# A new merged order of all steps in an eight-core vision-transformer kernel, without its eight extra matmuls

**Profiler page.** How to read it: one execution, slowest core, us unless ns; L and a number is a source line. 1 busy time by engine, 2 the same in 40 slices (tenths; PEclk the granted TensorE clock), 3 DMA queues, 4 the chain that set the end, 5 groups by cost and what they waited for, 6 DMA issues and landing times.

```text
span 262.4 us, 7353 instructions; the slowest of 8 cores (261.3 to 262.4 us)
## 1 busy us (share of the span) xinstructions
PE 250.2 (95%) x2794; PEld 202.2 (77%) x2794; DVE 207.8 (79%) x516; ACT 192.9 (73%) x335; POOL 64.3 (24%) x54
## 2 busy tenths in 40 slices
PE   7899999999999999999999999999999899999894
PEld 5699987788899768867687767687666676869894
DVE  6369857786786999699899998879879777796852
ACT  1016479897778968989988999894799999927510
POOL 9012321203830640007603149001300001204000
PEclk9999999999999999999999999999999999999999
DMA  5996666833468428055000550027100100001011
GB/s 129 267 309 192 184 167 157 223 109 89 119 202 239 128 49 233 5 143 142 3 1 4 142 141 5 1 46 187 52 3 3 48 3 0 2 2 46 0 50 46
DMA packets 11920, 25.41 MB, mean 97 GB/s; under 512 B 3175, under 2 KB 6510, under 8 KB 11886
## 3 DMA queue, kind: packets, MB, share of 16 engines
q1 hardware_dynamic: 11022, 24.33, 34.1%
q10 hardware_dynamic: 864, 0.61, 1.1%
HBM read 9.02 MB, written 1.22 MB: 39 GB/s over the span
## 4 chain that ended last, share of the span: by engine, by line
PE 43%; DVE 23%; ACT 15%; issue 7%; DMA 6%; SPq 3%; POOL 1%; ACTq 0%; DVEq 0%
PE psum L739 25%; ACT probs L1172 6%; PE psum L957 4%; DVE neg_max L1383 4%; PE psum L915 4%; DMA hid_rest<-in_x 3%; PE psum L1053 3%; ACT xn L1137 2%; DMA k_st_b<-qk_lo 2%; ACT hid L1197 2%; DVE qk_lo L1376 2%; PE psum L900 2%; PE psum L989 1%; PE psum L766 1%; DVE xT L1368 1%
## 5 line engine op out<-in xcount | busy, mean ns | idle before, releaser
L1172 ACT ACTIVATE probs<-psum 99x792 f32<-99x792 f32 x96 | 73.7, 832 | 9.2 <-PE psum L739 8.9
L1383 DVE TENSOR_REDUCE neg_max<-psum 99x4 f32<-99x788 f32 x48 | 45.0, 971 | 3.5 <-PE psum L739 3.2
L1225 POOL TENSOR_TENSOR rstd_b<-ve_b,neg_half 99x8 f32<-99x8 f32 (+1 forms) x8 | 10.7, 1337 | 126.2 <-DVE ve_b L1334 126.2
L1197 ACT ACTIVATE hid<-psum,bias_fc 128x396 f32<-128x396 f32 x48 | 26.1, 587 | 14.2 <-PE psum L739 13.4
L739 PE MATMUL psum<-probs,vt_a 99*32 99x198 f32 (+1 forms) x384 | 19.9, 335 | 0.3 <-ACT probs L1172 0.3
L739 PE MATMUL psum<-probs,vt_b 99*32 99x198 f32 (+1 forms) x384 | 19.4, 334 | 0.0
L1376 DVE SCALAR_TENSOR_TENSOR qk_lo<-psum,q_scale,qk_hi 128x396 fp32r<-128x396 f32 x24 | 14.1, 625 | 6.1 <-ACT qk_hi L1151 6.1
L739 PE MATMUL psum<-q_st_b,k_st_b 64*99 64x198 f32 x192 | 17.1, 278 | 1.2 <-issue 0.5
L739 PE MATMUL psum<-k_st_b,q_st_b 63*99 63x198 f32 x192 | 16.3, 273 | 1.2 <-DVE neg_max L1383 0.5
L739 PEld LDWEIGHTS psum<-q_st_b,k_st_b 64*99 64x99 f32 x192 | 11.5, 161 | 7.6 <-issue 4.0
L957 PE MATMUL psum<-w_fc_l,img_high 128*99 128x192 f32 x120 | 16.9, 255 | 0.1
(11 more groups left out here) (152 smaller groups left out, 585.6 us busy)
## 6 DMA issues: line engine op xcount, KB each, us to landing
img<-in_x SPq DMA_DIRECT2D x12, 297.0 KB, 5.1
q_st_a<-qk_hi SPq DMA_DIRECT2D x16, 148.5 KB, 2.8
k_st_a<-qk_hi SPq DMA_DIRECT2D x16, 148.5 KB, 2.9
q_st_b<-qk_hi SPq DMA_DIRECT2D x16, 148.5 KB, 2.8
k_st_b<-qk_hi SPq DMA_DIRECT2D x16, 148.5 KB, 2.9
q_st_a<-qk_lo SPq DMA_DIRECT2D x8, 148.5 KB, 3.0
k_st_a<-qk_lo SPq DMA_DIRECT2D x8, 148.5 KB, 3.3
q_st_b<-qk_lo SPq DMA_DIRECT2D x8, 148.5 KB, 2.8
```

The lines of the kernel that those rows point to most:

```text
L1172: nc.scalar.activation(probs[0:T, 2 * (w % GROUPS) + n % 2, :, :], psum[0:T, t:t + 2, 0:TP], func, bias=bias)\
L1197: ins = nc.scalar.activation(hid[:, k, :], psum[:, t, 0:TP], ACT.Gelu, bias=bias_fc1[:, n % 6:n % 6 + 1])
L1225: nc.gpsimd.tensor_tensor(rstd[k][:, first:2, :], ve[k][:, first:2, :], neg_half[:, 4 * first:8].rearrange("p (a b) -> p a b", b=4), ALU.p ...
L1383: nc.vector.tensor_reduce(dst, src, AX.X, ALU.max, negate=True).then_inc(sem[f"bank_read{t}"], 1)
```

**Starting point.**

| | before |
|---|---|
| time, median of 3 (lowest to highest), us | 264.15 (264.09 to 288.27) |
| profiled execution: time, us | 264.26 |
| its span on the slowest core, us | 262.4 |
| spans of the 8 cores, us | 261.3 to 262.4 |
| PE busy | 250.2 us, 95% |
| DVE busy | 207.8 us, 79% |
| ACT busy | 192.9 us, 73% |
| POOL busy | 64.3 us, 24% |
| mean granted TensorE clock of a core | 0.997 to 1.000 |

**Task.**

```python
h = tokens(x, W, b, class_token, pos_embed)          # (64, 197, 192): 196 patches of 768, and a class token
# layer a: 12 heads of 16
q, k, v = split(layernorm(h) @ w_qkv_a); qk = (q * SCALE) @ k.T
attn = 1 + qk + qk**2 / 2; attn = attn / attn.sum(-1)
h = h + (attn @ v) @ w_proj_a + b_proj_a
# layer b, on y = layernorm(h); h is added again at the end
n = ln(y) * g1 + b1                                   # other g, b for the two halves of the batch
a = softmax(q(n) @ k(n).T * scale) @ v(n) @ w_proj_b + b_proj_b
# first half of the batch: a as it is. second half ("small"): sum over i of gumbel[i] * a,
# with the first 12, 6, 4 heads and the first 192, 96, 64 channels kept
y2 = y + a
m = gelu((ln(y2) * g2 + b2) @ w_fc1 + b_fc1) @ w_fc2 + b_fc2     # 768 hidden; in the small half again three masked ones
h = h + y2 + m
```

**Change tried.** The merged order is replaced as a whole; each engine still runs the same steps, in another order, and the banks of PSUM follow the new order. In it TensorE changes its tiling (the array used whole, in rows of 64 or in columns of 32) 159 times in place of 147. FILL and FILL_HELD are emptied, so three matmuls ahead of step (1, a, tok, 2), three ahead of (2, b, max, 8) and two ahead of (3, b, score, 2) are gone.

```diff
--- before.py
+++ after.py
@@ -23,8 +23,8 @@
 STREAMED = 3
 WARM = 2
 GROUPS = 3
-FILL = {(1, "a", "tok", 2): 3, (2, "b", "max", 8): 3}
-FILL_HELD = {(3, "b", "score", 2): (0, 2)}
+FILL = {}
+FILL_HELD = {}
 BACKS = 4
 KEEP_CH = [D, D // 2, D // 3]
 KEEP_HEADS = [HEADS, HEADS // 2, HEADS // 3]
@@ -372,14 +372,14 @@
 
 
 MERGE = """
-Q2 S R A Q2 R S2 A5 T A R2 A S Q R E S E2 A2 R T S E A2 Q A S A2 E2 T A2 E2 I3 E2 I2 A3 I S A E3 R A2 B A2 B2 Q A2 E B A
-R A I E R B2 I B2 Q B E A2 I2 A2 T E3 I A2 E2 I2 A T A3 E2 F2 E3 A2 M3 I F2 E2 R E M2 I M A F S F S F3 A I M I M E4 A4 M
-E M E A3 I3 E2 I3 J2 E2 J I D I E J D3 M3 I2 J A J M I D2 I E D M J3 A D A I2 A3 I M I D3 E M I E C3 A D A I E A2 E2 A I
-R M E M C3 M2 I A N I2 A3 N E M C M N H C2 H M2 A I A I H2 M A E A E2 M H A2 N M H M N E H N E N E H E N2 H2 E I A M I
-A3 E2 G E2 G2 H A H M A M2 I2 E I M2 R A G3 A E3 I M2 E A M G2 I M G A L2 A2 I M L2 I A2 L2 I A2 E A L2 E I2 E I L I2 E
-L2 M2 L M K3 I A I4 M3 E2 K A K M K I2 E2 A I2 E K E A2 K2 M P2 M2 I E A P2 A2 P2 A3 M I A I A5 P2 M A3 M E M3 E I E O2
-A O M2 P A2 M P M I E P2 O2 I E3 M O E I E5 I E I E I E M3 E M E O3 E2 I M2 E M E M E3 M2 E I E4 I2 E M2 E2 M I3 E I3 M
-E M I7 M3 I4 M5 I M3 I M11
+Q2 S R A Q2 R S2 A3 Q A S A T A R S E R E2 Q A R A S3 A R T E2 Q T E A3 E A R I4 E A E2 I R2 T I Q A6 E3 A2 B A2 B A E B
+R A B A2 B I B3 E I E B I2 E A E3 A3 I E2 I A2 E F3 E3 A4 T F E3 I A F A F I2 F3 I2 E3 A2 M2 I3 E A4 E2 M3 I2 M I J2 I2
+J M E2 S D I D J3 I M D A D M2 A2 E I D E A M I D M2 A2 E D E S J3 D A M A I2 A M2 D3 E2 C2 A2 I2 C M A2 D I E A I E2 M2
+C M2 R C A2 N C E N A M A N I2 M H2 C3 I E H M H E H M E M2 I H N A E M H M I2 N2 H2 N E N2 E H E A2 E H E M I A I G3 H
+E2 M I E2 M2 A2 E I2 M I A2 E A2 M G E3 A G A R G M G2 I G L2 A L A I M A3 L M2 I A2 L I E A4 L E I L I E2 I2 M L M K L2
+I E2 K2 L2 M2 E I E I M I3 A M3 E A K E K2 A2 I3 A I A K2 A K E2 P2 A2 M P A I A2 P A3 M A3 M2 A E2 I A2 M2 I A2 M P M
+P2 E3 I P2 E2 I E M I E2 P E P O P M E M O M2 E I M I E O3 E O M3 I E M I E I2 O E O2 E4 M3 E3 M E3 M2 E I2 E2 M2 E I3 E
+M I2 M E M I5 M I3 M2 I4 M5 I M13 I M
 """
 
 
```

**Effect.** The kernel now needs 0.67% less time.

The new kernel takes 263.33 us, the one before 264.5 us (medians of 20 runs each, 1.2 us apart). The ratio is 0.9933, with a 95% interval of 0.9915 to 0.9951, which is 1.8 us, or 0.7%, less. The ratios here leave out the runs in which cores of a die take some per cent longer at a lower granted clock, and so are not exactly the quotients of the medians. The prediction had 263.0 us in a range of 259.5 to 268.5.

What follows compares the result with a forecast made beforehand. TensorE was taken to bound the kernel, busy 250.2 of 262.4 us. Removing 2.5 us of matmuls and adding 1.1 us of tiling changes, waits unchanged, gave 264.15 - 1.4, or 262.8 us; predicted 263.0 us, range 259.5 to 268.5.

Steps and rivals of the forecast that it cites:

- the eight extra matmuls take 2.5 us off the bounding engine: On TensorE, the three removed groups of extra matmuls take 0.83, 0.94 and 0.70 us, 2.5 us together.
- 12 more changes of tiling cost 1.1 us: On TensorE, 12 added changes, priced from slowest like matmuls taking 0.08 to 0.10 us over the median: 1.1 us.
- the new order waits as long as the old: TensorE's waits in the middle stay at 4.8 us; called the uncertain term, some 2 us either way.
- both ends are alike: First loads and the last pair's last 14 steps stand alike in both orders, only pair 2's output one step from the end.
- The rival, that the clock falls once the extra matmuls are gone: New waits leave TensorE looking idle; clock falls to 1.2 GHz for a while, 272 us; slower by over 2%: chance 0.17.

**Why the total was right and its terms were not.**

The time fell by 1.8 us by the ratio (0.9933, 0.9915 to 0.9951) and by 1.2 us by the medians (264.5 to 263.33 us), and 1.4 us had been forecast. The sum came out well, but its terms did not. That was luck: one term was too large, one too small, and a third, put at nothing, was the largest of all.

The main cause is the new order itself. With eight extra matmuls put back ahead of the same three steps, the new order still took 263.33 us against 264.76, ratio 0.9939 (0.9916 to 0.9963): 1.6 us by the order alone. The prediction had counted the order as a loss of 1.1 us by its 12 more changes of tiling, with TensorE's waits as long as before. On an undisturbed core it costs more in changes of tiling than that, some 2.7 us, and has some 4.9 us less of waits, most of them too short to show as idle time.

- **That the eight extra matmuls take 2.5 us off the bounding engine.** This term was too large. In the old order, leaving out the five in the middle gave 1.0 us (ratio 0.9961, 0.9946 to 0.9975), and leaving out all eight no more (0.9974, 0.9949 to 0.9998). The first three, 0.83 us, stood in a wait of TensorE at 19 us for the next image's parts: without them that stretch is idle, and the next group starts no earlier. The five take 1.64 us on the timeline and push what follows back by 1.50 us (0.87 at 164 us, 0.63 at 196), but without them the next scores wait 0.46 and 0.28 us longer for ScalarE and VectorE, which leaves 0.8 us; on undisturbed cores the whole stretch from the first group behind the first two images to the last transposes of normalized rows is 0.8 us shorter (220.06 to 219.24 us). In the new order the middle core gains 0.8 us by their absence (260.5 to 259.7 us), but the slowest core's time shows none of it (263.33 us with all eight, 263.43 with the first three, 263.33 with none). The step that failed here was to take an engine's busy time as time on its critical path without looking at what it stood in front of.

- **That 12 more changes of tiling cost 1.1 us.** The sign was right and the price too small. The same matmuls, once in two runs of one shape and once with 14 more changes between 64-row halves and the whole array, took 1.82 and 4.22 us: 0.17 us a change, or 2.0 us for 12. The rows had shown a matmul behind a change as 0.08 to 0.10 us longer. They don't show that the matmuls behind it also start later: in a run they start 0.09 us apart, and one that stands alone between two changes takes 0.26 us from start to start. The Trainium skill, page "TensorEngine Tiling (Array Packing)", section "Key Properties", states that switching the tiling mode drains TensorE; the trace agrees in that a change costs time, 0.26 us in place of 0.09, but it doesn't show the array empty, as the first matmul behind a change starts 0.18 us after the last one before it, which is listed with 0.25 us.

- **That the new order waits as long as the old.** This was the step that missed most. Over that same stretch the old order without extra matmuls needs 219.2 us on an undisturbed core, the new order 217.0. TensorE changes tiling 161 times in the old order and 177 times in the new (165 before the extra matmuls went; the difference of 12 is the one the change names). At 0.17 us each, 16 more are 2.7 us, so all else must have fallen by 2.2 + 2.7 = 4.9 us. Visible idle time accounts for 1.7 us of it (5.36 to 3.65 us): the waits for row maxima fell from 1.3 to 0.6 us, and waits of 0.4 us for normalized rows and for hidden parts went away. The other 3.2 us are an inference from those terms, and no row shows them as idle. They would be waits shorter than a matmul's own 0.25 us, during which the engine still counts as busy with the one before. The rows say where most of them lay. The 576 matmuls of scores and maxima stand in 60 groups in the old order and in 65 in the new; from each group's start to what follows they take 45.3 and 42.3 us, of which 2.7 and 1.5 us are idle times of over 0.15 us. Without those they still took 1.8 us less, with five more groups, which at 0.17 us each makes some 2.6 us of the 3.2. The price itself comes out much the same in the kernel's own rows: an estimate that fits the time between two changes as a sum over its matmuls and one price per kind of change gives 0.13 to 0.17 us a change, 2.5 us for the 16. Which steps hid which of these waits stays open.

- **That both ends are alike.** Nearly: the last 18.0 us of TensorE's work are the same in both, but the new order makes and stores pair 2's output right ahead of the last one. From TensorE's last matmul to the end it needs 3.8 to 4.1 us in place of 3.5. With that output alone put back to its early place the end needs 3.4 to 3.6 us and the kernel took 262.39 us (ratio 0.992, 0.9881 to 0.9959, which overlaps the new kernel's).

- **The rival, that the clock falls once the extra matmuls are gone.** It came true on one core and didn't decide the median. The granted clock fell to 0.71 between 20 and 25 us on the slowest core of the profiled execution, behind the wait of 1.87 us that the first three had filled. That core lost 1.5 us by it against an undisturbed one, most of the 2.0 us between their spans (261.5 and 259.5 us). But a single core with a mean clock of 0.984 to 0.994 shows in 4 of 20 runs of the new kernel and in 3 of 12 with the first three put back, where the fall that was traced came at 12.6 us, ahead of them, and the median is 263.33 without and 263.43 us with them. Another fall, to 0.81 on two cores from 18 us on, came with all eight in place too, while TensorE was busy throughout. So the extra matmuls gained no time that the medians show; whether they make a fall behind that one wait rarer is left open by so few runs.

Why the slowest core gained less (1.6 to 1.8 us) than the middle one (2.3 us) also has a cause that rows show, beside such falls of the clock: at 182 us TensorE comes to the row-maximum matmuls of a late pair and on some cores finds the copy of keys into its stack not landed. In one execution of the new order that took 1.24 us of core 6 and none of core 5, whose spans were 260.0 and 258.7 us. In the three profiled executions of the new order without the five extra matmuls in the middle, 11 of 24 cores wait there, 0.4 to 1.4 us; with all eight extra matmuls none of 8 does, and in the old order one of 24, for 0.2 us. That fits what the five were worth in the new order: without them TensorE is there sooner, and on some cores the copy takes the gain back. What delays the copy on some cores and not on others was not tried.

**What to carry to other kernels.**

Filler matmuls on a full TensorE should be priced one group at a time: those that stand in a wait cost nothing when they stay and give nothing when they go, and those in a full stretch gave back 0.8 to 1.0 of 1.64 us. Price a change of tiling by the distances of starts across it and behind it (here together 0.17 us more than within a run), and weigh it against the waits that grouping by shape would open: here the order with 12 more changes was the faster one. When an order is made tighter, look at the slowest core and not only at one: the slack that goes is the one that had covered late copies.

**What the runs showed of the hardware that was not expected.**

- A change between 64-row halves and the whole array costs 0.17 us, with matmuls of 198 columns that otherwise start 0.09 us apart. Half of it can be seen as a longer matmul (0.33 in place of 0.25 us), the other half only in the starts.
- The granted clock of two neighbouring cores stood at 0.81 from 18 to 33 us while TensorE of one of them was busy all the time, and it had been busy for 4.00 of 4.00 us between 12 and 16 us, at a clock of 1.00. The other two cores of that die stayed at 1.00. Every set of three matmuls took 0.31 us there, between the 0.27 us of the full clock and the 0.50 us seen at 1.2 GHz, so this is a level of its own and not a mixture of the two. It shows on one chip, in 17 of 29 runs of the kernel before as well, and on another in none; what sets it off is open.
- In the run with 96 added matmuls, whose tiling changes behind every matmul or pair for a time, the granted clock of 5 of the 8 cores fell to 0.50 from about 168 to 172 us, though their TensorE counts as busy in all of it (on core 4 for 5.20 of 5.20 us before the fall and 3.50 of 3.50 in it).
- TensorE's busy share (95% before and after) hid the largest term. 1.7 us of visible idle time and, by the sum above, some 3 us of waits shorter than a matmul went away without the share changing.
